# Writing a convolution's band matrices to DRAM in 16 pieces inside another stage

## What was changed

The four DMAs in `constants` go; sixteen DMAs of a sixteenth of the matrices each are issued by SyncE in `ffn`, one in every fourth step from step 4 to step 64, behind the step's load, second load and store. SyncE's program in `ffn`, a hardware loop before, is written out for all 128 tiles. `local_convs` waits for sixteen DMAs instead of four. Nothing else differs.

```diff
+PIECES = 16
...
             sp.wait_ge(padded, 64)
-            for i in range(4):
-                sp.dma_start(d["bands"][:, 128 * i:128 * (i + 1), :].rearrange("p m c -> m p c"),
-                             fap(d["taps"], 128 * 192 * i + P - 1, [[192, 128], [-1, P], [1, 64]])).then_inc(bands_built, 16)
...
-            pipeline(sp, NT, [(0, load), (4, load_keep), (2, store_xnT)], unroll=4)
+            def build_bands(n, b):
+                i = n // 4 - 1
+                if n % 4 == 0 and 0 <= i < PIECES:
+                    m = 2 * D // PIECES
+                    sp.dma_start(d["bands"][:, m * i:m * (i + 1), :].rearrange("p m c -> m p c"),
+                                 fap(d["taps"], m * 192 * i + P - 1, [[192, m], [-1, P], [1, 64]])).then_inc(c["bands_built"], 16)
+
+            unrolled(NT, [(0, load), (4, load_keep), (2, store_xnT), (0, build_bands)])
...
-            sp.wait_ge(c["bands_built"], 64)
+            sp.wait_ge(c["bands_built"], 16 * PIECES)
```

## What the kernel has to compute

```python
def reference(x, ...):                       # x: [32, 512, 256], float32
    xn = layernorm(x)
    return x + attn(xn) + ffn(xn)

def ffn(x):                                  # 4-bit block quantisation of x, h and the weights
    h = silu(fp4_linear(x, w_gate)) * fp4_linear(x, w_up)
    return fp4_linear(h, w_down)

def attn(x):
    ...
    local_long  = causal_dwconv(v_in, fir_long.reshape(-1, 64))   # 64 taps for each of 256 channels
    local_short = causal_dwconv(v_in, fir_short.reshape(-1, 5))   # 5 taps
    ...
```

## Baseline

| what | us |
|---|---|
| time, median of 3 runs (lowest to highest) | 3654.36 (3652.74 to 3657.37) |
| the profiled execution's own time | 3648.2 |
| its span in the profile | 3646.7 |
| TensorE busy | 3213.5 (88%) |
| VectorE busy | 2892.8 (79%) |
| ScalarE busy | 1870.5 (51%) |
| GpSimd busy | 1525.8 (42%) |

### One profiled run, no edit

The page is one execution under the profiler, slowest core; times in us unless marked ns, Lnnn a source line. Parts: engine busy times, 40 slices in busy tenths (PEclk is TensorE's granted clock), DMA queues, the critical chain, the costliest instruction groups (busy, mean ns, idle before and its releaser), DMA issues. The chain is left out here.

```text
span 3646.7 us, 77520 instructions
## 1 busy us (share of the span) xinstructions
PE 3213.5 (88%) x23650; PEld 2276.5 (62%) x23650; DVE 2892.8 (79%) x8029; ACT 1870.5 (51%) x4338; POOL 1525.8 (42%) x2110
## 2 busy tenths in 40 slices
PE   1699999999999979999994698869999995999997
PEld 0366666666666645544442698857888883666665
DVE  3588888888888859988884799458986565999996
ACT  1344444444444448888884244312223235777775
POOL 0244544444455446666662000032322323555563
PEclk9999999999999999999997899978989996999998
DMA  9311111111111116677675999676667756667772
GB/s 206 83 56 56 56 56 58 58 58 58 56 56 55 57 45 184 167 181 181 167 187 136 244 299 288 234 150 152 166 154 178 171 123 200 198 210 219 220 220 80
DMA packets 795923, 521.78 MB, mean 143 GB/s; under 512 B 416392, under 2 KB 747296, under 8 KB 792608
## 3 DMA queue, kind: packets, MB, share of 16 engines
q1 hardware_dynamic: 781328, 487.76, 50.3%
q0 software_dynamic: 9600, 29.37, 2.4%
q10 hardware_dynamic: 4752, 1.50, 0.2%
HBM read 310.57 MB, written 224.66 MB: 147 GB/s over the span
## 5 line engine op out<-in xcount | busy, mean ns | idle before, releaser
L641 PE MATMUL banks<-wgu,f_xT 128*128 128x352 f32 x2048 | 642.0, 467 | 27.3 <-ACT f_xT L585 23.6
L641 PEld LDWEIGHTS banks<-wgu,f_xT 128*128 128x128 f32 x2048 | 379.9, 190 | 251.6 <-issue 59.2
L984 PE MATMUL banks<-p_xT,wqkv 128*128 128x512 f32 x768 | 370.1, 609 | 42.8 <-DVE p_y L812 29.9
L659 PE MATMUL banks<-wd,f_hT 128*128 128x256 f32 (+1 forms) x1536 | 377.5, 387 | 2.6 <-ACT f_hT L609 2.6
L1207 PE MATMUL banks<-l_win,l_band 128*64 128x64 f32 x4096 | 301.2, 335 | 77.8 <-DMA l_band<-bands_d 59.2
L1207 PEld LDWEIGHTS banks<-l_win,l_band 128*64 128x64 f32 x4096 | 299.4, 169 | 79.6 <-issue 79.6
L659 PEld LDWEIGHTS banks<-wd,f_hT 128*128 128x128 f32 (+1 forms) x1536 | 280.7, 189 | 98.7 <-issue 42.5
L614 ACT COPY f_dn<-banks 128x256 f32<-128x256 f32 x128 | 47.8, 374 | 511.2 <-PE banks L659 511.2
L810 DVE SCALAR_TENSOR_TENSOR p_y<-banks,taps,p_y 128x511 f32<-128x511 f32 x320 | 237.3, 741 | 57.6 <-ACT p_y L895 51.5
L1187 ACT COPY l_loc<-banks 128x512 f32<-128x512 f32 x128 | 133.1, 1040 | 246.9 <-PE banks L1207 246.9
L501 POOL TENSOR_TENSOR f_rs<-f_rs,nhalf 128x1 f32<-128x1 f32 x128 | 75.7, 592 | 429.7 <-DVE f_rs L535 429.7
(11 more groups left out here) (243 smaller groups left out, 7673.2 us busy)
## 6 DMA issues: line engine op xcount, KB each, us to landing
loc_d<-l_loc SPq DMA_DIRECT2D x16, 2048.0 KB, 13.2
s_qk<-qkT_d SPq DMA_DIRECT2D x64, 512.0 KB, 6.4
m_X<-loc_d SPq DMA_DIRECT2D x64, 512.0 KB, 6.3
bands_d<-taps_d SPq DMA_DIRECT2D x4, 4096.0 KB, 40.9
f_x<-in_hidden_states SPq DMA_DIRECT2D x128, 128.0 KB, 2.1
xnT_d<-f_xT SPq DMA_DIRECT2D x128, 128.0 KB, 1.9
f_keep<-in_hidden_states SPq DMA_DIRECT2D x128, 128.0 KB, 2.0
acc_d<-f_dn POOLq DMA_DIRECT2D x128, 128.0 KB, 2.1
```

Of the source, the lines that this page charges most:

```text
L641: ins = t.matmul(psum[2 + 2 * m + half][:, 0:GH], xT[:, b, 2 + k, :], c["wgu"][:, k, at:at + GH], start=k == 0, stop=k == 1)
L659: ins = t.matmul(psum[1][:, 0:D], hT[0:w, b, k, :], c["wd"][0:w, k, :], start=k == 0, stop=k == 5)
L984: ins = t.matmul(banks[:, p % 2, :], c["wqkv"][:, k, i // 2, (i % 2) * P:(i % 2 + 1) * P], xT[:, b, k, :], start=k == 0, stop=k == 1)
```

## Measured

New time over old: 0.9888, so faster.

| | before | changed |
|---|---|---|
| time, median of 4 runs each (lowest to highest), us | 3655.86 (3652.74 to 3659.53) | 3611.57 (3599.78 to 3621.07) |
| the profiled execution's own time, us | 3648.2 | 3612.64 |
| its span in the profile, us | 3646.7 | 3611.2 |
| mean granted TensorE clock | 0.951 | 0.949 |

The ratio is 0.9888, 95% interval 0.9859 to 0.9917: faster by 44.3 us at the medians, 1.1%.

A forecast was written before the change was run, and what follows sets the result against it. SyncE's DMA queue was taken to bound the preparation, the 9.3 us compute step per tile the feed-forward part. 3654.4 - 46 (earlier first load) + 4 (disturbed transfers) = 3612 us, range 3603 to 3634.

The forecast's parts named there:

- gain of 46 us: Start of the feed-forward part: first load goes out at about 68.5 instead of 114.6 us, 46 us less, all on the path.
- price of 4 us for the pieces: Feed-forward part: 0 to 0.5 us a piece for disturbed transfers, 4 us in all for sixteen pieces.
- The preparation is held by SyncE's queue, not by the compute engines.: Preparation: band matrices block SyncE's DMA queue until 81.7 us, fills until 108.5; ScalarE's last weight copy is over at 67.0.
- ScalarE's last weight copy ends the preparation at 67 us: Preparation without the bands: ends by ScalarE at 67 us, plus one to two for the block's end.
- The fills take 26.75 us by themselves.: Preparation: zero fills follow at 21 us, take 26.75 us and are issued by about 48, before ScalarE is done.
- A piece of 3.8 to 5.5 us fits into a slack of 6.7 us: Feed-forward loop: a 1 MB piece takes 3.8 to 5.5 us; with 6.7 us slack the next load lands in time.
- The way to the other side: Feed-forward loop: pieces take about 10 us, sixteen loads each 3.5 us late, 56 us lost, 3664 us; slower: 0.05.

## Afterwards

### Why the prediction was right

The main cause of the 44.3 us: 16.8 MB of band matrices stood in SyncE's queue ahead of the zero fills and of the first tile's load, and every compute engine waited for them from about 67 us on. With them out of the preparation the first load is issued at 70.4 us instead of 114.6, 44.3 us earlier, and the feed-forward part behind it is 0.6 us longer. That the measured medians differ by the same 44.3 us is chance, as their interval is 30 to 52 us. So is the closeness of the forecast of 3612 us to the 3611.57 measured: its gain of 46 us was 1.7 too large and its price of 4 us for the pieces 3.4 too large, which partly cancel.

Point by point:

- *The preparation is held by SyncE's queue, not by the compute engines.* Right. With sixteen pieces and SyncE's written-out program, but the pieces kept in the preparation, the time stayed at 3659.63 us, ratio 1.0007 (0.9984 to 1.003). With the fills put ahead of the bands and both kept in the preparation it was 3648.12 us, ratio 0.999 (0.9968 to 1.0011): the first tile was read at 111.0 us instead of 116.8. So the fills' place alone was worth 5.8 us in the trace; the load queued behind the bands made up the rest.
- *With the bands gone, ScalarE's last weight copy ends the preparation at 67 us, and the first load goes out at about 68.5 us, 46 us earlier.* The direction and nearly the size; it went out at 70.4. ScalarE's last copy ended at 70.0 instead of 67.0 us, and the stage's end took 0.3 us of the one to two allowed. ScalarE began late because its small weight loads were issued and landed late: its first computation starts at 29.5 us instead of 26.5. In the four kernels with the fills at 21 us it starts at 27.2 to 29.6, and the last two of those loads take 2.3 to 2.4 us to issue; in the two with the bands there it starts at 25.7 to 26.5, and they take 0.6. That the fills cause this was not tried by itself.
- *The fills take 26.75 us by themselves.* Wrong in size: alone they are issued in 10 us. The rest of the 26.75 us of the kernel before we read as the wait for room behind the last band DMA, so a part of the bands' cost was booked to the fills. It did not enter the sum, since ScalarE ended the stage either way.
- *A piece of 3.8 to 5.5 us fits into a slack of 6.7 us, the time from the landing of the next load to the first read of its tile.* Right. The load behind one piece, followed in the trace, took 7.1 us instead of 2.1, so the piece costs it 5.0; it landed 1.9 us before its tile was read. Behind the sixteen pieces VectorE waited for no load.
- *4 us for disturbed transfers.* Too much: with sixteen pieces the part was 0.6 us longer than before, and it was just as long, 1162.5 us, with the pieces kept in the preparation and only SyncE's program written out.
- *The way to the other side: a piece of about 10 us makes each tile 3.5 us late (10 - 6.7 is 3.3), and the engines stand still that long.* Pieces of 1 MB did not take so long. Pieces of 2 MB did, eight of them: the load behind one took 11.0 to 12.5 us, and seven tiles were read 2.8 us late each. But the engines did not stand still that long: the part was 6.2 us longer than with sixteen pieces, 0.8 a piece, as VectorE made up the rest out of its waits for TensorE. That rival's price held only far beyond the slack: with four pieces of 4 MB each tile was 11.2 us late (44.9 / 4), the part was 44.3 us longer, and the kernel took 3651.06 us, ratio 1.001 to the kernel before.

The order within a queue, on which all this rests, is also what the Trainium skill has in "DMA: Bandwidth & Descriptors", section "Queues, rings and completion order": each DMA engine takes the descriptors of one ring in order and goes round between the rings. The traces agree: behind a 4 MB piece a load in the same queue took 21.8 us, while a store issued into GpSimd's queue with 15 us of the piece to go landed in 6.5. Not run is the bands issued in the preparation from another engine's queue, so what part of the 44.3 us that would have saved is open.

### What to carry to other kernels

In this kernel a large transfer that nobody needed soon delayed all that stood behind it in its queue; look for a long issue row and ask what follows it. If such a transfer is moved into a later stage, cut it into pieces that fit the slack there: the time from the landing of the next load in that queue to the first use of its tile, plus the little that the consumer can catch up. The share of DMA time that is free does not show this: the DMA engines were 19% busy in the feed-forward part before, and four large pieces still cost it 44.3 us more than sixteen small ones of the same bytes.

### What the runs showed of the hardware

- SyncE was held in the issue that followed a large copy in its queue: a DMA of 128 KB, issued in 0.3 to 0.4 us otherwise, took 4.92 us to issue behind 1 MB and 19.48 us behind 4 MB in runs of 256 bytes. The copies themselves were issued in 0.56 and 0.58. The Trainium skill, "DMA: Bandwidth & Descriptors", section "Issuing engines are not separate DMA queues", calls the time to initiate a DMA "usually small relative to the DMA itself"; for the load behind 4 MB it was 19.48 of the 21.8 us to its landing, and there the measurement decides.
- The DRAM-to-DRAM copy in runs of 256 bytes went at about 5 us per MB: (21.8 - 7.1) / 3 = 4.9 from the loads behind 4 MB and 1 MB, and 75.09 / 16 = 4.7 from the issue times of sixteen pieces in a row.
